# Routed experts: rows of the next expert turned and split in chunks 2 to 5, additions of one expert unchained

## The edit

The turning of the next expert's rows moves from chunks 4, 5 and 6 to chunks 2, 3 and 4 (`TURN = 2`), and the split from chunks 5, 6 and 7 to 3, 4 and 5. The additions of one expert no longer wait for one another: only the first waits for all those of the expert before, and each waits for the eviction of its own tile, which now counts one by one. Since several additions can then be under way at once, the unfilled rows of the six tiles get different rows behind the output (`ET * P` of them instead of `P`), for which `fill` has six parts.

```diff
--- before.py
+++ after.py
@@ -79,7 +79,7 @@
     std = [sb(f"t_std{i}", [P, GT]) for i in (1, 2)]
     rstd = [sb(f"t_rstd{i}", [P, GT]) for i in (1, 2)]
     nmr = [sb(f"t_nmr{i}", [P, GT]) for i in (1, 2)]
-    fill = sb("t_fill", [P, REC])
+    fill = sb("t_fill", [P, ET, REC])
 
 
     ps_tok = ctx.enter_context(nc.psum_tensor("t_ps_tok", [P, GT, D], F32))
@@ -185,7 +185,7 @@
 
         pool.memset(fill[:], 0.0).then_inc(fill_ready, 1)
         pool.wait_ge(fill_ready, 1)
-        pool.iota(fill[:].bitcast(I32)[:, D:D + 1], pattern=[[0, 1]], base=N_TOK, channel_multiplier=1).then_inc(fill_ready, 1)
+        pool.iota(fill[:].bitcast(I32)[:, :, D], pattern=[[P, ET]], base=N_TOK, channel_multiplier=1).then_inc(fill_ready, 1)
 
         pool.wait_ge(ids_ready, 1)
         for g in range(NG):
@@ -258,11 +258,11 @@
         scale_first(0, 0, 0)
 
         act.wait_ge(fill_ready, 2)
-        act.dma_start(acc[N_TOK:, :], fill[:, 0:D]).then_inc(filled, 16)
+        act.dma_start(acc[N_TOK:, :].rearrange("(t p) d -> p t d", p=P), fill[:, :, 0:D]).then_inc(filled, 16)
         by_row = rows_for.rearrange("(e r) c -> r e c", e=E)
         for t in range(ET):
             n = P if t < ET - 1 else LAST_ROWS
-            act.dma_start(by_row[t * P:t * P + n], fill[0:n, :].unsqueeze(1).to_broadcast([n, E, REC])).then_inc(filled, 16)
+            act.dma_start(by_row[t * P:t * P + n], fill[0:n, t, :].unsqueeze(1).to_broadcast([n, E, REC])).then_inc(filled, 16)
 
         def body(s, l, b, par):
             two = not (isinstance(s, int) and s == 0)
@@ -1207,6 +1207,7 @@
 ES = 8
 WC = 3 * D
 SKIP = 1.0e6
+TURN = 2
 
 
 def experts(nc, ctx, io, x32, rows_for, acc):
@@ -1444,11 +1445,11 @@
 
         def send(e, t):
 
+            sent, ready = held(pool, e * (16 * ET) + 16 * JS), held(pool, e * ET + (JS + t + 1))
+            pool.wait_ge(iota_done, 2)
             if t == 0:
-                pool.wait_ge(y_read, e + (JS + 1))
-            count = held(pool, e * (16 * ET) + 16 * (JS + t))
-            pool.wait_ge(iota_done, 2)
-            pool.wait_ge(y_sent, count)
+                pool.wait_ge(y_sent, sent)
+            pool.wait_ge(y_read, ready)
             n = P if t < ET - 1 else LAST_ROWS
             pool.indirect_dma_start(out=acc[:, :], in_=yo[0:n, t, :], in_offset=None,
                                     out_offset=bass.IndirectOffsetOnAxis(ap=tok[0:n, t:t + 1].bitcast(U32), axis=0),
@@ -1520,8 +1521,8 @@
                 act.wait_ge(y_sent, 16 * JS + (16 * ET) * e)
                 for t in range(ET):
                     n = P if t < ET - 1 else LAST_ROWS
-                    ins = act.activation(yo[0:n, t, :], ps[0:n, 4 + t // 2, (t % 2) * D:(t % 2 + 1) * D], ACT.Copy, scale=gate[0:n, t:t + 1])
-                ins.then_inc(y_read, 1)
+                    act.activation(yo[0:n, t, :], ps[0:n, 4 + t // 2, (t % 2) * D:(t % 2 + 1) * D], ACT.Copy,
+                                   scale=gate[0:n, t:t + 1]).then_inc(y_read, 1)
             if has_next(j, e):
                 high_weights(j, e, FC - 1)
 
@@ -1547,10 +1548,10 @@
                     result(*last)
                 if has_next(j, e) and m >= 1:
                     high_weights(j, e, m - 1)
-                if has_next(j, e) and 4 <= m < 7:
-                    if m == 4 and e is not None:
+                if has_next(j, e) and TURN <= m < TURN + 3:
+                    if m == TURN and e is not None:
                         act.wait_ge(f_ready, j + 1)
-                    read_turned(0 if e is None else e + 1, m - 4)
+                    read_turned(0 if e is None else e + 1, m - TURN)
         jobs(act, body)
         result(JS + E - 1, None, E - 1)
 
@@ -1634,8 +1635,10 @@
                     pe.wait_ge(place_ready, 1)
                 elif e is None and not is_last_shared(j):
                     pe.wait_ge(y_read, j - 1)
+                elif e is None or isinstance(e, int) and e == 0:
+                    pe.wait_ge(y_read, j)
                 else:
-                    pe.wait_ge(y_read, j)
+                    pe.wait_ge(y_read, e * ET + JS)
             for t in range(GT if e is None else ET):
                 n = P if t < ET - 1 else LAST_ROWS
                 g = [x[:, m % 2, t * P:t * P + n] for x in (g_hi, g_lo)]
@@ -1665,8 +1668,8 @@
                     down(j, b, e, m - 1)
                 elif last:
                     down(*last, FC - 1)
-                if has_next(j, e) and 4 <= m < 7:
-                    turn(0 if e is None else e + 1, m - 4)
+                if has_next(j, e) and TURN <= m < TURN + 3:
+                    turn(0 if e is None else e + 1, m - TURN)
             if is_first(j):
 
                 pe.wait_ge(hot_ready, 1)
@@ -1826,8 +1829,8 @@
                     n = CAP
                 dve.wait_ge(g_hi_ready, k + 1)
                 dve.tensor_tensor(g_lo[:, m % 2, 0:n], g32[:, 0:n], g_hi[:, m % 2, 0:n].bitcast(F32), ALU.subtract).then_inc(g_lo_ready, 1)
-                if m >= 5 and has_next(j, e):
-                    split_expert(0 if e is None else e + 1, m - 5)
+                if TURN < m < TURN + 4 and has_next(j, e):
+                    split_expert(0 if e is None else e + 1, m - TURN - 1)
                 if m == 7 and has_next(j, e):
                     gates(0 if e is None else e + 1)
                 if m == 1 and e is None and not is_last_shared(j):
@@ -1925,7 +1928,7 @@
     nc = bacc.Bacc("TRN2", target_bir_lowering=False, num_devices=1)
     io = {name[3:]: nc.dram_tensor(name, v.shape, mybir.dt.from_np(v.dtype), kind="ExternalInput").ap()
           for name, v in arrays.items()}
-    acc = nc.dram_tensor("out", (N_TOK + P, D), F32, kind="ExternalOutput").ap()
+    acc = nc.dram_tensor("out", (N_TOK + ET * P, D), F32, kind="ExternalOutput").ap()
     program(nc, io, acc)
     got = run_bass_kernel_spmd(nc, [arrays], core_ids=[0]).results[0]["out"]
     return got[:N_TOK].reshape(2, N_TOK // 2, D)
```

## The computation

```python
h = _layernorm(x, ln_g, ln_b).reshape(Tn, D)                 # Tn = 4096, D = 256
top_vals, top_idx = jax.lax.top_k(h @ Wr, TOP_K)             # TOP_K = 2
gates = jax.nn.softmax(top_vals, axis=-1)
...
xe = jnp.zeros((E_ROUTED, CAPACITY, D), h.dtype).at[idx, pos_c].set(h[tok], mode='drop')
a = jnp.einsum('ecd,edf->ecf', xe, W1)                       # F = 1024
b = jnp.einsum('ecd,edf->ecf', xe, W3)
ye = jnp.einsum('ecf,efd->ecd', jax.nn.silu(a) * b, W2)
out_slots = ye[jnp.clip(idx, 0, E_ROUTED - 1), jnp.clip(pos_c, 0, CAPACITY - 1)]
out_slots = out_slots * (gat * keep.astype(gat.dtype))[:, None]
routed = jnp.zeros((Tn, D), h.dtype).at[tok].add(out_slots)
shared = jax.nn.silu(h @ W1s) * (h @ W3s) @ W2s
out = routed + SHARED_SCALE * shared
```

## Where the time went without the edit

| | |
|---|---|
| median of three executions | 3198.9 us (3195.32 to 3201.23) |
| the profiled execution, span | 3198.2 us |
| PE, PEld, DVE, ACT, POOL busy | 91%, 79%, 57%, 50%, 14% |
| load of one chunk of weights, 384.0 KB, from issue to landing | 3.1 us |
| rows of the next expert (650.0 KB), issue, at one boundary | 2828.82 us |
| first product of that expert behind the boundary | 2828.35 us |
| granted clock from 3120 to 3159 us | 1.00 |
| granted clock over five microseconds from 2773.4, 2828.3, 2885.3, 2941.0, 2998.0, 3053.7, 3110.3 us (the seven boundaries) | 0.69, 0.50, 0.66, 0.50, 0.66, 0.50, 0.66 |

### Its profile

The page is one execution under the profiler, slowest core; times in us unless marked ns, Lnnn a source line. Parts: engine busy times, 40 slices in busy tenths (PEclk is TensorE's granted clock), DMA queues, the critical chain, the costliest instruction groups (busy, mean ns, idle before and its releaser), DMA issues. The chain is left out here.

```text
span 3198.2 us, 58709 instructions
## 1 busy us (share of the span) xinstructions
PE 2922.1 (91%) x21972; PEld 2542.4 (79%) x21972; DVE 1835.2 (57%) x3414; ACT 1595.6 (50%) x2709; POOL 441.6 (14%) x325
## 2 busy tenths in 40 slices
PE   4999999999999999986999977899996999999995
PEld 4888888888888888875778866787876888899995
DVE  3566666666665666655857664876756434444441
ACT  1556655665555565655455544445553333444442
POOL 4000000000000000001110100111113143243532
PEclk8999999999999999998999998999997899999998
DMA  7100000000000000000000000000002112233321
GB/s 160 45 7 10 10 10 10 10 7 10 10 10 10 10 10 7 10 5 13 9 16 7 15 7 8 9 15 9 7 15 86 35 35 38 73 74 83 86 69 19
DMA packets 54838, 86.19 MB, mean 27 GB/s; under 512 B 8839, under 2 KB 34670, under 8 KB 54728
## 3 DMA queue, kind: packets, MB, share of 16 engines
q1 hardware_dynamic: 32816, 62.31, 6.4%
q0 software_dynamic: 16560, 16.89, 3.9%
q10 hardware_dynamic: 5352, 5.46, 0.6%
HBM read 62.30 MB, written 27.62 MB: 28 GB/s over the span
## 5 line engine op out<-in xcount | busy, mean ns | idle before, releaser
L252 ACT ACTIVATE t_h<-t_ps_h,t_b 128x512 f32<-128x512 f32 x384 | 266.3, 693 | 418.0 <-issue 349.9
L496 DVE TENSOR_TENSOR t_h_lo<-t_h,t_h_hi 128x512 fp32r<-128x512 f32 x384 | 265.2, 691 | 246.2 <-ACT t_h_hi L253 246.2
L318 PE MATMUL t_ps_h<-t_a_hi,t_w_hi 128*128 128x512 f32 x768 | 313.9, 409 | 9.8 <-ACT t_h_hi L253 8.1
L318 PE MATMUL t_ps_y<-t_h_hi,t_w_hi 128*128 128x512 f32 x768 | 303.3, 395 | 5.0 <-DVE t_h_lo L496 3.3
L320 PE MATMUL t_ps_y<-t_h_hi,t_w_lo 128*128 128x512 f32 x768 | 301.3, 392 | 0.0
L319 PE MATMUL t_ps_h<-t_a_lo,t_w_hi 128*128 128x512 f32 x768 | 300.9, 392 | 0.0
L320 PE MATMUL t_ps_h<-t_a_hi,t_w_lo 128*128 128x512 f32 x768 | 300.3, 391 | 0.0
L319 PE MATMUL t_ps_y<-t_h_lo,t_w_hi 128*128 128x512 f32 x768 | 299.6, 390 | 0.0
L1597 PE MATMUL e_ps<-e_f_hi,e_w_hi 128*128 (+2 forms) x704 | 258.9, 368 | 25.4 <-DVE e_f_lo L1727 25.4
L253 ACT ACTIVATE t_h_hi<-t_ps_h,t_b 128x512 fp32r<-128x512 f32 x384 | 265.0, 690 | 0.0
L1599 PE MATMUL e_ps<-e_f_hi,e_w_lo 128*128 (+2 forms) x704 | 255.1, 362 | 0.0
(11 more groups left out here) (252 smaller groups left out, 6893.0 us busy)
## 6 DMA issues: line engine op xcount, KB each, us to landing
e_w_stage<-in_we SPq DMA_DIRECT2D x64, 384.0 KB, 3.1
t_w_stage<-in_wf SPq DMA_DIRECT2D x56, 256.0 KB, 2.6
a_w_stage<-in_wa SPq DMA_DIRECT2D x17, 512.0 KB, 3.5
rows_for<-t_fill ACTq DMA_DIRECT2D x5, 910.0 KB
e_xr<-rows_for SPq DMA_DIRECT2D x7, 650.0 KB
out<-e_ht SPq DMA_DIRECT2D x8, 512.0 KB, 3.2
out<-e_yo POOLq DMA_DIRECT2D x8, 512.0 KB
t_a<-in_wqo SPq DMA_DIRECT2D x6, 512.0 KB, 5.6
```

The source lines that it names most:

```text
L252: act.activation(h32[:, m % 2, :], ps_h[:, m % 2, :], ACT.Relu, bias=b1[:, l, m:m + 1])
L318: pe.matmul(out, lhs[0], rhs[0], start=start, stop=False)
L496: dve.tensor_tensor(h_lo[:, m, :], h32[:, m % 2, :], h_hi[:, m, :].bitcast(F32), ALU.subtract).then_inc(h_lo_ready, 1)
```

## Measured

The edit saved 1.5% of the run time.

The changed kernel takes 3149.18 us (median; 3145.5 to 3153.36) beside 3197.77 us of the kernel before in the same comparison: 48.6 us less, ratio 0.9845 with an interval of 0.9834 to 0.9857. The profiled execution has a span of 3143.8 us and was the fastest of its kernel, so the two traces differ by 54.4 us (3198.2 to 3143.8), more than the medians do. What follows on single stages is read from traces, the totals from medians.

A forecast was written before the change was run, and what follows sets the result against it. TensorE was taken to bound the seven routed experts. Waits 25.4, clock 14.2 and tail 15 sum to 54.6 us less, or 3144 us; likeliest 3145 us, range 3138 to 3160.

The forecast's parts named there:

- The wait: At the seven expert boundaries, TensorE's waits for the last split of the next expert's rows, 25.4 us in sum, disappear.
- The slower outcome: Next expert's rows not landed when chunk 2 turns them: six TensorE waits, over 9 us each, about 3206 us; slower 0.015.
- The clock: Behind the seven boundary stops, full speed instead of the low granted clock does the same work in 14.2 us less.
- Every stop pulls the clock down: Behind every such boundary stop of TensorE the granted clock is down, 0.50 or 0.66 over the next five microseconds.
- The tail: Last expert's six additions, unchained: issue in 9.4 us instead of 23.45, first 1.8 us sooner; 15.9 us, taken as 15.
- transfers that queue: At the last expert's additions, transfers may queue, so 15 us was taken instead of 15.9.
- The fill: The larger fill was claimed to be hidden, with no time counted for it.
- The sum: Over the whole kernel, 25.4 + 14.2 + 15 = 54.6 us less, or 3144 us.

## Looking back

### Why the prediction was nearly right, and which steps missed

**Main cause.** TensorE, the engine that bounds the routed experts, used to stop for 3.3 to 3.9 us at each of seven boundaries, because VectorE finished splitting the next expert's rows in the last chunk only; and behind each of these stops its granted clock was down, to 0.50 or about 0.66 of full speed over five microseconds (0.69 behind the first). With the rows split two chunks earlier both are gone: the stretch from the first routed product to the last eviction went from 391.0 to 353.6 us at a clock of 1.00 throughout. With the early turn and split alone, the additions still chained, that stretch was 353.6 us too and the kernel 35 us faster (ratio 0.9891); with the unchained additions alone it stayed at 391.1 us and the kernel was 10 to 12 us faster (ratio 0.9963, 0.9949 to 0.9977).

**The wait, forecast as 25.4 us less: right.** The row of waits for the split summed to 25.4 us, and the trace after has none. Nothing took its place: the next expert's first product starts 0.11 us behind the start of the last product of the chunk before. The slower outcome that the prediction named, about 3206 us because the next expert's rows have not landed when TensorE turns them, did not happen: at one boundary they were issued at 2822.48 us and first turned at 2837.43 us, 15 us later, and TensorE waited for them nowhere. (Six waits of a little over 9 us on top of 3144 us would have made about 3200 us, not 3206.) With the rows turned one chunk later, the kernel took the same time, 3147.96 us beside 3149.18 us.

**The clock, forecast as 14.2 us back: right in kind, slightly small.** Up to the last eviction the traces differ by 41.4 us, and 41.4 - 25.4 = 16.0 us is the clock's share. The sum of 14.2 us took only five microseconds behind each stop, and at the three boundaries that read 0.50 the low clock lasted longer. Over ten microseconds the seven boundaries read 0.85, 0.69, 0.83, 0.69, 0.83, 0.70 and 0.83, and ten times what each lacks to 1.00, summed, is 15.8 us. The size also differs from one execution to the next: in a second profile of the kernel before, where only two boundaries were that slow, the routed experts took 389.5 us and the clock's share comes out at 14.3 us.

That the stop, and not the transfers that ran beside it, lowered the clock is shown by both kernels. Behind the last boundary of the kernel before the DMA share was 0.00 and the clock 0.66. In the changed kernel the transfers of the next rows and weights, at a DMA share of 0.71 to 0.73, run beside products at a clock of 1.00. The Trainium skill, "TensorE: Matmul & The Clock Gate", section "The HAM clock gate", says that the array's clock is either 1.2 or 2.4 GHz and that the lower one is what idleness brings; the traces agree, with 0.50 (1.2 GHz) over five microseconds behind three stops of 3.6 to 3.7 us and 1.00 (2.4 GHz) in the whole stretch without them.

**Every stop pulls the clock down: not so.** The prediction spoke of every such stop, those of 3.3 to 3.9 us, and I then took it for a property of stops as such. With the split's last piece, half of one low part, put back into chunk 7, TensorE stopped for 1.1 to 1.8 us at the same seven places, and the clock stayed at 1.00; the experts took 10.1 us more for 8.4 us of stops. So the old split cost more than its waits show because the stops were long: with 10.2 us of them in place of 25.4 us, all of the clock was back. Between 1.8 and 3.3 us no stop was measured.

**The tail, forecast as 15 us: mis-sized, 13.0 us in the trace.** The forecast had worked out 15.9 us and kept 0.9 us for transfers that queue. The trace falls 2.9 us short of 15.9 us, and for other reasons. The first addition starts 1.26 us behind the start of the last eviction instead of 2.55, which is 1.3 us and not 1.8. The six additions take 11.72 us from first to last instead of the worked-out 9.4, since GpSimd stands for 2.71 us ahead of the third; with the additions alone unchained the same gap was 2.67 us. Between additions of the expert before it every gap was 0.30 us. What the gap is, is open: the profile names no engine or transfer that releases it. The kernel before already had a sign of it: its third addition started 5.15 us behind the second, the others 4.5 to 4.7 us behind the one ahead, and it alone behind the first was not released by a landing. From the last addition's issue to the end it is 7.8 us before and after, which shows no sign that the transfers queued.

**The fill, forecast as hidden: not settled, and doubtful.** The enlarged fill alone ran at a ratio of 1.0007 (0.9998 to 1.0017), between 0.6 us less and 5.4 us more. But the routing, a stage ahead of the experts whose lines the change does not touch, took 111.7 and 113.7 us in two profiles of the kernel before, and 115.0 to 118.3 us in one profile each of six kernels with the larger fill. Over its first 60 us the clock was 0.63 in the first two and 0.52 to 0.57 in the six. The prediction gave no row for counting this term as nothing; how the fill would lower the clock no run shows.

**The sum.** 54.6 us were forecast, and the two traces differ by 54.4, which is luck: the clock gave 1.8 us more and the tail 2 us less, and the routing's 4.4 us more were made up by 4.4 us less in the stages ahead of it. Those stages are unchanged but for the fill, and the routing began at 2425.0 us in the profile of the changed kernel, between 2426.4 and 2431.0 us in the other seven. The profiled execution of the changed kernel was its fastest. The medians differ by 48.6 us, with an interval of 45.7 to 53.1 us, 6 us less than the forecast. How much of these 6 us is the fill and how much is execution to execution stays open.

In the changed kernel the unfilled rows of the six tiles have different rows behind the output, and the first addition of an expert still waits for all those of the expert before. The Trainium skill, "DMA: Bandwidth & Descriptors", section "Rules for kernel authors", says that an accumulating transfer reads its destination and writes it later, so that another write that lands in between is lost unless one waits for the first. No run here shows that. It is a reason to keep the wait between experts, since a token's row can be added to by two of them. The rows behind the output are not returned, and no run leaves their separation out, so whether it is needed is not shown.

### What to carry to other kernels

Where one engine bounds a loop of jobs, look at what its first instruction in the next job waits for, and move the end of that preparation out of the last chunk; one chunk of slack was enough here. A stop of TensorE of some 3.6 us cost its length plus the slow products behind it (25.4 + 16.0 us for seven), and one of 1.1 to 1.8 us little more than its length (10.1 us for six that sum to 8.4). The chain of dependent transfers cost time only where no other work ran beside it: the same unchaining brought 10 to 12 us behind the last expert and nothing behind the six before. Two windows in different profiles are best laid at the same distance from the start of their stage, as an unchanged stage can begin microseconds apart.

### What the runs showed of the hardware that was not expected

Stops of TensorE of 1.1 to 1.8 us left the granted clock at 1.00 at all seven boundaries, while stops of 3.3 to 3.9 us were followed by 0.50 to 0.69 over five microseconds in the kernel before. Stops of the same length were not followed by the same clock: behind four of 3.62 us it was 0.66 twice and 0.50 twice.

An indirect addition of 128 rows of 1 KB is issued every 1.86 us (1.56 us and a gap of 0.30) when nothing is waited for, and about every 4.6 us when each waits for the landing of the one before. The third of the last expert's six is the exception in all eight profiles: 4.2 to 4.3 us behind the second when unchained, about 5.1 us when chained.

In the first 60 us of the routing TensorE was busy for 46.80 us at a clock of 0.63 in the kernel before, and for 48.58 us at 0.52 in the changed kernel, whose lines there are the same (it has the larger fill).
